# Low-rank products of a quantized feed-forward layer in row and column tiles of TensorE

### What does this kernel compute?

```python
# B, S, D, H, R = 4, 2048, 2048, 8192, 16
x = layernorm(x + attention(x))
w_up = ((w_up_q - 7.5) * repeat(w_up_scale, 64, axis=1)).T       # D x H
x2 = relu(x @ w_up + b_up + x @ w_up_lora_a @ w_up_lora_b)
w_down = ((w_down_q - 7.5) * repeat(w_down_scale, 64, axis=1)).T # H x D
x = layernorm(x + x2 @ w_down + b_down + x2 @ w_down_lora_a @ w_down_lora_b)
```

### Which lines change?

The up products of rank 16 are taken four chains at a time. Four banks (0 to 3) serve the up chains; after the first matmul of every fourth chain, four matmuls follow with 32 rows each (row tiles 0, 32, 64, 96 of the array), one for each bank. `t1` is evicted once, without masks. For the down part, the thin matmuls write 32 output rows each, in four column tiles; their four partial products stand in four stripes of 32 partitions, and the second factor `bdnl` is repeated in four stripes, so that the last matmul sums them. Each group's thin product now goes through two of the four banks 4 to 7, which also serve the down chains, and VectorE sums the groups in `s_t2a`. `bupl` grows from 16 to 31 blocks of 128 columns and `adn` from 16 to 32 columns a block; `su`'s second buffer is loaded later and lies elsewhere.

```diff
@@ TensorE
             def up(u, b):
                 g = up_group(u, b)
-                bank = g % 2
                 e.wait_ge(v_udq, u + 1)
-                if g < 2:
+                if g < 4:
                     e.wait_ge(v_o, 29 + g)
                 else:
-                    e.wait_ge(a_up, g - 1)
+                    e.wait_ge(a_up, g - 3)
                 for c in range(DC):
-                    e.matmul(pb[bank][:, :], uw[u % 4][:, c, :], x1T[:, c, b * 512:b * 512 + 512],
-                             start=(c == 0), stop=False)
-                if u == 0:
+                    mm = e.matmul(pb[g % 4][:, :], uw[u % 4][:, c, :], x1T[:, c, b * 512:b * 512 + 512],
+                                  start=(c == 0), stop=(g % 4 == 3 and c == DC - 1))
+                    if g % 4 == 3 and c == 0:
+                        up_lora(g)
+                if g % 4 == 3:
+                    mm.then_inc(p_up, 1)
+
+            def up_lora(g):
+
+                if g == 3:
                     e.wait_ge(d_bupl, 16)
-                    e.wait_ge(a_t1, 4 * (b + 1))
-                e.matmul(pb[bank][:, :], s_bupl[:, u // 4 * 128:u // 4 * 128 + 128],
-                         t1z[:, u % 4, b * 512:b * 512 + 512], start=False, stop=True).then_inc(p_up, 1)
-
-            def down_lora_in(g):
+                e.wait_ge(a_t1, 1 if g == 3 else 2)
+                blk = lora_block(g)
+                for q in (3, 0, 1, 2):
+                    b = g // 4 if g < 8 else q % 2
+                    rows = slice(32 * q, 32 * q + 32)
+                    mm = e.matmul(pb[q][:, :], s_bupl[rows, blk * 128:blk * 128 + 128],
+                                  s_t1[rows, b * 512:b * 512 + 512], start=False, stop=(q != 3))
+                    if q != 3:
+                        mm.then_inc(p_up, 1)
+
+            def bank_dn(m):
+                if m >= 4:
+                    e.wait_ge(v_dn, m - 3)
+                return 4 + m % 4
+
+            def down_lora_in(g, m):
+
                 for b in range(2):
+                    bank = bank_dn(m + b)
                     for i in range(GS):
-                        mm = e.matmul(pb[6 + b][0:R, :], w_adn[:, GS * g + i, :],
-                                      x2[:, i, b * 512:b * 512 + 512],
-                                      start=(g == 0 and i == 0), stop=(g == NG - 1 and i == GS - 1),
-                                      skip_group_check=True)
-                    if g == NG - 1:
-                        mm.then_inc(p_ad, 1)
+                        j = 32 * (i % 4)
+                        mm = e.matmul(pb[bank][j:j + 32, :], w_adn[:, GS * g + i, :],
+                                      x2[:, i, b * 512:b * 512 + 512], start=(i < 4), stop=(i >= 4))
+                    mm.then_inc(p_ad, 1)
@@ ScalarE
-                for k in range(4):
-                    e.activation(t1z[:, k, b * 512:b * 512 + 512], pb[4 + b][:, :], AF.Copy,
-                                 scale=s_mask[:, k:k + 1]).then_inc(a_t1, 1)
+                e.activation(s_t1[:, b * 512:b * 512 + 512], pb[4 + b][:, :], AF.Copy).then_inc(a_t1, 1)
@@ VectorE, the down part of a group
-                            e.tensor_add(a, pb[2 + k % 4][:, :], a).then_inc(v_dn, 1)
+                            e.tensor_add(a, pb[4 + m % 4][:, :], a).then_inc(v_dn, 1)
+                            if k == 7:
+                                for b in range(2):
+                                    m = NM * g + 8 + b
+                                    e.wait_ge(p_ad, 2 * g + b + 1)
+                                    t2 = s_t2a[:, b * 512:b * 512 + 512]
+                                    if g == 0:
+                                        e.tensor_copy(t2, pb[4 + m % 4][:, :]).then_inc(v_dn, 1)
+                                    else:
+                                        e.tensor_add(t2, pb[4 + m % 4][:, :], t2).then_inc(v_dn, 1)
```

More of the change, by code:

```diff
@@ L21 @@
 NG = NU // GS
+NB = NU // 2 - 1
+NM = NP * NS + 2
 RSQH = float(1.0 / np.sqrt(D))
@@ L45, in up_group, with lora_block @@
     return 4 * b + u if u < 4 else 2 * u + b
+def lora_block(g):
+    return max(g // 4 - 1, 0)
 def up_done(u):
@@ L68, in build_program @@
     aup = dram("aup", [128, DC * 128], F32, kind="ExternalInput")
-    bupl = dram("bupl", [128, NU // 4 * 128], F32, kind="ExternalInput")
+    bupl = dram("bupl", [128, NB * 128], F32, kind="ExternalInput")
     wd = dram("wd", [NG * NP, 128, GS * 512], I8, kind="ExternalInput")
@@ L72, in build_program @@
     bdn = dram("bdn", [1, D], F32, kind="ExternalInput")
-    adn = dram("adn", [128, NU * R], F32, kind="ExternalInput")
+    adn = dram("adn", [128, NU * 32], F32, kind="ExternalInput")
     bdnl = dram("bdnl", [128, D], F32, kind="ExternalInput")
@@ L104, in build_program @@
     s_uq8 = [sb(f"s_uq8{i}", 2048, I8, RR + 2 * KB * i) for i in range(3)]
-    s_su = [sb(f"s_su{i}", GS * 128, BF16, RR + 6 * KB + 2 * KB * i) for i in range(2)]
-    s_bupl = sb("s_bupl", NU // 4 * 128, BF16, RR + 10 * KB)
-    s_t2 = sb("s_t2", TO, BF16, RR + 14 * KB)
+    s_su = [sb(f"s_su{i}", GS * 128, BF16, RR + (6 + 50 * i) * KB) for i in range(2)]
+    s_bupl = sb("s_bupl", NB * 128, BF16, RR + 8 * KB)
     s_uw = [sb(f"s_uw{i}", 2048, BF16, RR + 16 * KB + 4 * KB * i) for i in range(4)]
@@ L111, in build_program @@
     s_aup = sb("s_aup", DC * 128, BF16, RR + 40 * KB)
-    s_t1z = sb("s_t1z", 4 * TO, BF16, RR + 56 * KB)
+    s_t1 = sb("s_t1", TO, BF16, RR + 58 * KB)
+    s_t2a = sb("s_t2a", TO, F32, RR + 60 * KB)
+    s_t2 = sb("s_t2", TO, BF16, RB)
     s_x2 = sb("s_x2", GS * TO, BF16, RA)
@@ L121, in build_program @@
     s_id = sb("s_id", 128, BF16, CO + 448)
[L122 to L133, removed]
+    s_adn = sb("s_adn", NU * 32, BF16, CO + 704)
+    s_one = sb("s_one", 1, F32, CO + 4800)
+    s_eps = sb("s_eps", 1, F32, CO + 4832)
+    s_cq = sb("s_cq", NS, F32, CO + 4896)
+    s_mx = [sb(f"s_mx{i}", 8, F32, CO + 4928 + 32 * i) for i in range(2)]
+    s_sum = [sb(f"s_sum{i}", 8, F32, CO + 4992 + 32 * i) for i in range(2)]
+    s_bn = sb("s_bn", NS * NP * 6, F32, CO + 5056)
+    s_mv = sb("s_mv", NS * 2, F32, CO + 5824)
+    s_sdv = sb("s_sdv", NS, F32, CO + 5888)
+    s_rs = sb("s_rs", NS, F32, CO + 5920)
+    s_nm = sb("s_nm", NS, F32, CO + 5952)
     def v3(t, n):
@@ L140, in build_program @@
     ring = [v3(t, 512) for t in s_ring]
-    acc, x2, t1z, uw = v3(s_acc, D), v3(s_x2, TO), v3(s_t1z, TO), [v3(t, 128) for t in s_uw]
+    acc, x2, uw = v3(s_acc, D), v3(s_x2, TO), [v3(t, 128) for t in s_uw]
     uq8, dq8, dw = [v3(t, 128) for t in s_uq8], [v3(t, 512) for t in s_dq8], [v3(t, 512) for t in s_dw]
-    w_aup, w_adn, bnst = v3(s_aup, 128), v3(s_adn, R), v3(s_bn, NP * 6)
+    w_aup, w_adn, bnst = v3(s_aup, 128), v3(s_adn, 32), v3(s_bn, NP * 6)
     with contextlib.ExitStack() as stack:
@@ L176, in build_program @@
             "v_o", "v_bn", "v_ag", "v_rs", "v_x1", "v_nm"))
-        v_udq, v_ddq, v_bd, v_dn, v_t2, v_y = (S(n) for n in (
-            "v_udq", "v_ddq", "v_bd", "v_dn", "v_t2", "v_y"))
+        v_udq, v_ddq, v_bd, v_dn, v_y = (S(n) for n in (
+            "v_udq", "v_ddq", "v_bd", "v_dn", "v_y"))
         def gpsimd_prog(e):
@@ L211, in gpsimd_prog @@
             e.dma_start(s_bupl[:, :], bupl[:, :]).then_inc(d_bupl, 16)
-            e.dma_start(s_su[1][:, :], su[:, GS * 128:2 * GS * 128]).then_inc(d_su[1], 16)
             e.wait_ge(p_o, 24)
@@ L216, in gpsimd_prog @@
             e.dma_start(s_sd[:, :], sd[:, :]).then_inc(d_sd, 16)
+            e.dma_start(s_su[1][:, :], su[:, GS * 128:2 * GS * 128]).then_inc(d_su[1], 16)
             e.dma_start(s_bdnl[:, :], bdnl[:, :]).then_inc(d_bdnl, 16)
@@ L436, in down_lora_in, with down @@
-                    if g == NG - 1:
-                        mm.then_inc(p_ad, 1)
-            def down(g, k, s, d):
+                        j = 32 * (i % 4)
+                        mm = e.matmul(pb[bank][j:j + 32, :], w_adn[:, GS * g + i, :],
+                                      x2[:, i, b * 512:b * 512 + 512], start=(i < 4), stop=(i >= 4))
+                    mm.then_inc(p_ad, 1)
+            def down(g, m, s, d):
                 e.wait_ge(v_ddq, 2 * (4 * g + d) + 2)
-                if 32 * g + k >= 4:
-                    e.wait_ge(v_dn, 32 * g + k - 3)
+                bank = bank_dn(m)
@@ L443, in down @@
                 dt = dw[3] if g == NG - 1 and d == 3 else dw[(4 * g + d) % 3]
                 for i in range(GS):
-                    mm = e.matmul(pb[2 + k % 4][:, :], x2[:, i, s * 128:(s + 1) * 128], dt[:, i, :],
+                    mm = e.matmul(pb[bank][:, :], x2[:, i, s * 128:(s + 1) * 128], dt[:, i, :],
                                   start=(i == 0), stop=(i == GS - 1 and g < NG - 1))
                 if g == NG - 1:
-                    e.wait_ge(v_t2, 1 + s // 4)
-                    mm = e.matmul(pb[2 + k % 4][:, :], s_t2[:, s * 128:(s + 1) * 128],
+                    e.wait_ge(v_dn, NM * g + 1 + s // 4)
@@ L450, in down @@
```

(62 more changed lines are left out.)

### What did one profiled run look like?

One profiled execution on the slowest core, in us unless ns is written; L12 is line 12 of the kernel. 1 busy time (PEld: TensorE's weight loads), 2 busy tenths in 40 slices (PEclk: granted clock), 3 DMA queues, 4 the chain that ended last, 5 costly groups with the idle time before them and its releaser, 6 DMA issues.

```text
span 1682.8 us, 19297 instructions; the slowest of 8 cores (1680.3 to 1682.8 us)
## 1 busy us (share of the span) xinstructions
PE 1640.7 (97%) x7760; PEld 746.3 (44%) x7760; DVE 643.5 (38%) x667; ACT 259.4 (15%) x394; POOL 68.2 (4%) x130
## 2 busy tenths in 40 slices
PE   6699999999999999999999999999999999999997
PEld 2244444444444444544444444444444444444443
DVE  0111002232100025754486454445544544544557
ACT  0211112322111100235010010010010110100112
POOL 6010100000000000000000000000000000000000
PEclk9899999999999999999999999999999999999999
DMA  9997453009363642142021030020020110210114
GB/s 146 168 169 126 69 81 51 1 7 259 60 97 54 100 64 38 32 107 63 13 63 32 13 82 25 19 70 19 26 70 13 48 47 13 57 32 13 32 51 150
DMA packets 37622, 108.56 MB, mean 65 GB/s; under 512 B 4384, under 2 KB 6432, under 8 KB 36256
## 3 DMA queue, kind: packets, MB, share of 16 engines
q0 software_dynamic: 19680, 54.83, 21.7%
q1 hardware_dynamic: 17856, 52.49, 10.3%
HBM read 153.74 MB, written 8.39 MB: 96 GB/s over the span
## 4 chain that ended last, share of the span: by engine, by line
PE 95%; DMA 2%; POOL 1%; issue 0%; DVE 0%; ACT 0%; DVEq 0%; ACTq 0%; POOLq 0%
PE pb L421 26%; PE pb L445 26%; PE pb L285 25%; PE pb L345 7%; PE pb L397 7%; DMA s_ring<-wq 2%; PE pb L432 2%; PE pb L426 2%; POOL s_xT L188 1%; POOL s_ring L189 1%; PE pb L382 0%; PE pb L408 0%; PE pb L449 0%; PE pb L330 0%; DVE s_acc L755 0%
## 5 line engine op out<-in xcount | busy, mean ns | idle before, releaser
L421 PE MATMUL pb<-s_x1T,s_uw 128*128 128x512 bf16 x2048 | 462.9, 379 | 0.0
L445 PE MATMUL pb<-s_dw,s_x 128*128 128x512 bf16 x2048 | 449.6, 379 | 0.0
L445 PEld LDWEIGHTS pb<-s_dw,s_x 128*128 128x128 bf16 x2048 | 199.8, 98 | 243.2 <-issue 3.5
L421 PEld LDWEIGHTS pb<-s_x1T,s_uw 128*128 128x128 bf16 x2048 | 200.3, 98 | 241.2
L737 DVE TENSOR_TENSOR s_acc<-pb,s_acc 128x512 f32<-128x512 f32 x224 | 154.1, 691 | 215.7 <-PE pb L445 215.2
L664 DVE SCALAR_TENSOR_TENSOR s_uw<-s_uq,s_su 128x2048 bf16<-128x2048 int8 x64 | 146.6, 2291 | 197.2 <-PE pb L426 197.2
L575 ACT ACTIVATE s_x<-pb,s_bu 128x512 bf16<-128x512 f32 x128 | 87.9, 687 | 772.9 <-PE pb L426 772.9
L681 DVE SCALAR_TENSOR_TENSOR s_dw<-s_dq,s_sd 128x2048 bf16<-128x2048 int8 x64 | 145.9, 2283 | 5.6 <-DMA s_sd<-sd 5.6
L285 PE MATMUL pb<-s_pT,s_ring 128*128 128x512 bf16 x512 | 110.8, 379 | 1.9 <-ACT s_pT L515 1.9
L345 PE MATMUL pb<-s_xT,s_gT 128*128 128x512 bf16 x512 | 111.8, 379 | 0.0
L397 PE MATMUL pb<-s_ring,s_ctx 128*128 128x512 bf16 x512 | 111.5, 379 | 0.0
(11 more groups left out here) (78 smaller groups left out, 615.2 us busy)
## 6 DMA issues: line engine op xcount, KB each, us to landing
s_uq<-wu SPq DMA_DIRECT2D x64, 256.0 KB, 2.6
s_dq<-wd SPq DMA_DIRECT2D x32, 512.0 KB, 4.0
s_ring<-wk POOLq DMA_DIRECT2D x16, 512.0 KB, 30.2
s_ring<-xn POOLq DMA_DIRECT2D x16, 512.0 KB, 11.9
s_acc<-xr SPq DMA_DIRECT2D x8, 1024.0 KB, 17.2
s_ring<-wv POOLq DMA_DIRECT2D x16, 512.0 KB, 11.9
s_ring<-wo POOLq DMA_DIRECT2D x16, 512.0 KB, 11.5
y<-s_acc SPq DMA_DIRECT2D x16, 512.0 KB, 3.6
```

The costliest lines, as they stand in the source:

```text
L421: e.matmul(pb[bank][:, :], uw[u % 4][:, c, :], x1T[:, c, b * 512:b * 512 + 512], start=(c == 0), stop=False)
L445: mm = e.matmul(pb[2 + k % 4][:, :], x2[:, i, s * 128:(s + 1) * 128], dt[:, i, :], start=(i == 0), stop=(i == GS - 1 and g < NG - 1))
```

### What were the times without the change?

| What | Before |
|---|---|
| Time, median of 3 runs | 1684.27 us |
| The profiled execution, its time | 1684.37 us |
| Its span, slowest core (all: 1680.3 to 1682.8) | 1682.8 us |
| TensorE busy with matmuls | 1640.7 us, 97% |
| TensorE weight loads | 746.3 us, 44% |
| VectorE busy | 643.5 us, 38% |
| ScalarE busy | 259.4 us, 15% |
| Granted TensorE clock, mean of the cores | 0.994 to 0.995 |
| Share of TensorE in the chain that ended last | 95% |

### What was predicted before the run?

TensorE was taken as the bound in the feed-forward stages: 1684.3 - 42.4 (thin matmuls side by side) + 12.8 (switches) = 1654.7 us. Predicted 1655 us, range 1641 to 1672; within 2% had chance 0.62.

### Faster or slower?

The kernel now needs 1.7% less time.

The changed kernel takes 1655.16 us (median of 4 runs, 1654.01 to 1655.74) against 1684.27 us before, 29.1 us less. The ratio is 0.9826, with a 95% interval of 0.9807 to 0.9846: faster by 1.7%, which is within 2%.

The account below looks back on a forecast made before the run.

Parts of the forecast that it names:

- Four thin matmuls in different tiles hold TensorE for the time of one: Feed-forward up and down products: four streaming side by side leave a quarter of 56.6 us on TensorE, 42.4 us less.
- Each switch between the full array and tiles exposes 0.16 us, 12.8 us in all: Around up and down runs: the array empties at each of 80 switches, exposing a matmul's 159 ns tail, 12.8 us more.
- VectorE and ScalarE have slack: Evictions and low-rank sums: four accumulators leave more time per eviction than two, added sums are short; no time charged.
- The strongest way to the slower side, tiles one after the other at 1705 us: Thin matmuls: tiles run serially, each switch also exposes a 98 ns weight load, 20.8 us, for 1705 us; slower 0.05.

### Why was the prediction right, and which of its terms were not?

The forecast was 1655 us, made of 42.4 us saved by running thin matmuls side by side, less 12.8 us for switches. 1655.16 us were measured. The main step is shown; two of the lesser ones were wrong by nearly the same amount, about 6 and 5.4 us, in opposite directions. That the times agree to within 1 us is luck.

- **Four thin matmuls in different tiles hold TensorE for the time of one. Right, and the main cause.** Before, the 256 low-rank products of the feed-forward held TensorE for a full pitch each, 0.216 us from the start of one matmul to the next. Fewer rows alone save nothing: with 512 columns, matmuls over 32 rows in a single tile, and matmuls with 16 or 32 output rows, kept this pitch. With the four up products of every group put into one row tile and the rest of the change kept, the time rose by 20.4 us, to 1674.6; with all the down products in one column tile it rose by 19.9 us, to 1674.1. Together that is 40.3 us, against 3/4 x 256 x 0.216 = 41.5 us. The Trainium skill, "TensorE: Matmul & The Clock Gate", says in Part 3 that matmuls in distinct tiles run concurrently; its section "Why this matters for your kernels" adds that a single one over 32 rows takes as long as one over 128. Both agree with the traces, where the four matmuls of 384 ns fill 0.40 us, and in a single tile 1.03 us.

- **Each switch between the full array and tiles exposes 0.16 us, 12.8 us in all. Too large.** The mechanism held, the size did not. For the up products, going into tiles and back costs 0.20 us, about 0.10 us a switch: four of them in four tiles cost 0.42 us, of which one pass is 0.22, as issuing every four twice showed (14.46 us from one four to the next, instead of 14.24). That is 32 x 0.20 = 6.4 us. The tail of a matmul's record (379 ns less its pitch) is not what a switch exposes. For the down products there was almost nothing to charge. Their thin matmuls, with 16 output rows, paid for entering and leaving already in the kernel before, though the forecast took no row of it to show a switch. There a run of sixteen started 0.08 us later than the pitch of the 64 full matmuls ahead of it gives (900.64 to 914.54 us), and took 3.56 us where sixteen pitches are 3.46; after the change it is 0.11 us (900.81 to 914.74 us), and 0.98 us where four pitches are 0.86. So the pair went from 0.18 to 0.23 us, 0.4 us in eight runs. Weight loading, too, stood idle on both sides of the run for longer than the 0.12 us usual between loads, as the timeline of the kernel before shows:

```profile
914.54 0.74 PEld L432 LDWEIGHTS pb<-s_x,s_adn 128*16 128x16 bf16 x5 [0.42 <-issue]
...
918.09 0.55 PEld L445 LDWEIGHTS pb<-s_dw,s_x 128*128 128x128 bf16 x4 [0.43 <-issue]
```

  After the change it is 0.42 us on both sides. The new cost of switches is thus about 7 us, 6 less than forecast. That changing the mode drains the engine, as the Trainium skill has it in "TensorEngine Tiling (Array Packing)", Tiling Modes, agrees with these gaps of about 0.10 us.

- **VectorE and ScalarE have slack. Wrong in one place, ScalarE in the first group, worth 5.4 us.** The forecast looked at how much time four banks leave for an eviction, not at when evictions become ready. The change releases three chains at once, where each had been released by itself. In the second half of the first group's up part ScalarE has a scaling of the accumulator, 2.08 us, behind every eviction of 0.69 us. With one chain each 3.67 us both fitted, with 1.00 us of idle time left. With three at once they queue, and TensorE waited 2.91 us for the third eviction on every core. On three of eight cores the granted clock then fell to the lower level (0.50 on the slowest), for another 1.7 to 2.9 us. With only those evictions taken ahead of the scalings, wait and fall were gone on all cores and the kernel took 1648.95 us. That the fall came from the wait is likely and not proven: over all profiles 14 of 32 cores with this wait (2.5 to 2.9 us) show it and none of 16 without, but in one kernel that kept the wait, the one with all down products in one column tile, no core shows it.

- **The strongest way to the slower side, tiles one after the other at 1705 us. Not so.** Even with one kind of tile made serial the kernel stayed faster than before.

The sum that the runs support is 41.5 us, less 7 us of switches: 34.5 us, and the kernel with those evictions taken first gained 1683.5 - 1649.0 = 34.5 us. The 5.4 us lost in the first group leave 29.1 us for the changed kernel, as measured; on its slowest core the trace has 2.91 us of wait and 2.93 us of lower clock for them.

### What carries over to other kernels?

A thin matmul costs the pitch of a full one, and tiles bring that down only if the matmuls that follow each other sit in different tiles: four in one tile gained nothing here. Charge the pair of switches (0.2 us here) to the whole run, so put many passes into one run, and look whether thin matmuls pay for it already. When work is released in batches, look on the receiving engine for long instructions that stand between the short ones: its share of busy time (15% here) tells nothing of that. A wait of TensorE can cost twice its length when the granted clock falls behind it, as on one core here (2.91 us, then 2.93 us).

### What did the runs show of the hardware that was not expected?

- Entering or leaving tiles costs about 0.10 us in row tiles (0.20 us the pair) and 0.11 us in column tiles (0.23 us the pair), less than the 0.16 us by which a matmul's record is longer than its pitch.
- A matmul with 16 output rows that asks for no tile shows the same idle weight loading (0.42 us) at the borders of its run as one in a column tile, and pays 0.18 us for the pair.
- The same wait of 2.91 us on eight cores was followed by the lower clock on three of them, and by the full clock on five; in one case the 64 matmuls behind it took 16.91 us in place of 13.98. In the kernels with one more part changed it was six of eight cores (one row tile, a wait of 2.48 us), five (every four up products twice, 2.91 us) and none (one column tile, 2.91 us). What sets one core or kernel apart from another stays open.
